# The first load of the expanded taps moved from the sync engine's queue to ScalarE's

**Trace summary.** One profiled execution on the slowest core, in us unless ns is written; L12 is line 12 of the kernel. 1 busy time (PEld: TensorE's weight loads), 2 busy tenths in 40 slices (PEclk: granted clock), 3 DMA queues, 4 the chain that ended last, 5 costly groups with the idle time before them and its releaser, 6 DMA issues.

```text
span 213.1 us, 4943 instructions; the slowest of 8 cores (211.2 to 213.1 us)
## 1 busy us (share of the span) xinstructions
PE 206.0 (97%) x1967; PEld 169.6 (80%) x1967; DVE 180.0 (84%) x371; ACT 151.3 (71%) x220; POOL 31.9 (15%) x44
## 2 busy tenths in 40 slices
PE   7799979999999999999999999999899999999995
PEld 6798869888989889998444444788788888888885
DVE  6588899999999889997898984999999979992084
ACT  2488899999998994562069669999759959921400
POOL 3022388700000000000005004101000300110110
PEclk9999999999999999999999999999999999999999
DMA  5999998794788001564427978996685450081073
GB/s 104 278 330 316 334 330 286 219 240 155 246 253 230 17 0 31 218 226 121 122 78 139 206 196 121 214 258 207 113 264 212 55 141 4 0 136 64 0 105 98
DMA packets 11782, 35.53 MB, mean 167 GB/s; under 512 B 1616, under 2 KB 2384, under 8 KB 9616
## 3 DMA queue, kind: packets, MB, share of 16 engines
q1 hardware_dynamic: 9216, 30.34, 45.6%
q0 software_dynamic: 2256, 4.76, 15.5%
q10 hardware_dynamic: 288, 0.13, 0.2%
HBM read 27.36 MB, written 7.86 MB: 165 GB/s over the span
## 4 chain that ended last, share of the span: by engine, by line
PE 54%; issue 12%; DMA 12%; DVE 10%; ACT 9%; POOL 1%; SPq 1%; DVEq 0%; POOLq 0%; ACTq 0%
PE C L1333 7%; DMA out<-T 6%; PE Y L1418 5%; PE Y L1518 5%; PE Y L1422 5%; PE Y L1437 5%; PE Y L1519 5%; PE Y L1520 5%; DMA out<-xres 3%; DMA T<-tconv 3%; PE C L1356 3%; PE C L1518 2%; PE C L1519 2%; PE C L1520 2%; ACT junk L552 2%
## 5 line engine op out<-in xcount | busy, mean ns | idle before, releaser
L1418 PE MATMUL Y<-h,W 128*128 128x256 f16 (+1 forms) x208 | 55.4, 297 | 0.6 <-DVE xres L999 0.4
L1422 PE MATMUL Y<-h,W 128*128 128x256 f16 (+1 forms) x208 | 55.3, 296 | 0.0
L524 POOL DMA_DIRECT2D out<-T x14 | 12.1, 863 | 149.5 <-ACT T L630 138.4
L552 ACT ACTIVATE junk<-raw 128x2048 bf16<-128x2048 f32 x16 | 30.6, 1910 | 3.1 <-DMA raw<-wt 2.8
L1333 PE MATMUL C<-T,xh 128*128 128x256 f16 (+1 forms) x336 | 29.3, 246 | 1.3 <-issue 0.4
L1437 PE MATMUL Y<-h,W 128*128 128x256 f16 (+1 forms) x208 | 29.9, 297 | 0.0
L1333 PEld LDWEIGHTS C<-T,xh 128*128 128x128 f16 x336 | 26.3, 98 | 3.9 <-DVE xf L869 1.3
L1418 PEld LDWEIGHTS Y<-h,W 128*128 128x128 f16 x208 | 20.3, 97 | 7.7 <-DVE xres L999 0.6
L1437 PEld LDWEIGHTS Y<-h,W 128*128 128x128 f16 x208 | 20.1, 98 | 7.4
L1422 PEld LDWEIGHTS Y<-h,W 128*128 128x128 f16 x208 | 20.3, 98 | 6.7
L1518 PE MATMUL Y<-xf,W 128*128 128x256 f16 x88 | 24.0, 273 | 0.6 <-DVE W L899 0.6
(11 more groups left out here) (219 smaller groups left out, 474.4 us busy)
## 6 DMA issues: line engine op xcount, KB each, us to landing
raw<-wt SPq DMA_DIRECT2D x16, 1024.0 KB, 10.2
xres<-xr SPq DMA_DIRECT2D x16, 256.0 KB, 5.9
out<-xres SPq DMA_DIRECT2D x15, 256.0 KB, 3.5
xf<-xc SPq DMA_DIRECT2D x7, 516.0 KB, 10.4
out<-T POOLq DMA_DIRECT2D x14, 256.0 KB, 5.7
T<-tconv SPq DMA_DIRECT2D x2, 384.0 KB, 7.5
xf<-xc SPq DMA_DIRECT2D x2, 258.0 KB, 6.3
cw_sb<-cw SPq DMA_DIRECT2D x1, 144.0 KB, 2.3
```

Of the source, the lines that this page charges most:

```text
L552: nc.scalar.activation(junk[:, 0:n], x, ACT.Abs, scale=times, accum_out=col).then_inc(x_sum, 1)
L1418: nc.tensor.matmul(o, w0, hh, start=kb == 0, stop=False)
L1422: nc.tensor.matmul(o, w1, hh, start=False, stop=False)
```

**Starting point.**

| | before |
|---|---|
| time, median of 3 runs | 214.87 us (214.72 to 215.81) |
| time of the profiled execution | 215.47 us |
| its span (slowest core, of 211.2 to 213.1) | 213.1 us |
| TensorE matmul busy | 206.0 us (97%) |
| VectorE busy | 180.0 us (84%) |
| ScalarE busy | 151.3 us (71%) |
| chain that ended last: DMA `T<-tconv` | 3% of the span |

**Task.**

```python
def cond(x, c, weight, c_weight, bias):           # x (32, 128, 2048)
    out = lax.conv_general_dilated(x, weight, window_strides=(1,), padding=[(4, 4)],
                                   dimension_numbers=('NCH', 'OIH', 'NCH'), feature_group_count=4)
    return out + jnp.einsum('nd,od->no', c, c_weight)[:, :, None] + bias[None, :, None]

def ffn(x, W_base, b_base, lora_A, lora_B, router_W, router_b, domain_prior, active):
    y = jnp.einsum('bth,oh->bto', x, W_base) + b_base          # 2048 x 2048 weights
    z = jnp.einsum('bth,erh->bter', x, lora_A[active])
    contribs = jnp.einsum('bter,eor->bteo', z, lora_B[active]) * 2.0
    logits = jnp.einsum('bth,eh->bte', x, router_W) + router_b
    alpha = softmax(log(domain_prior[active] + 1e-12) + logits[..., active])
    return y + jnp.einsum('bteo,bte->bto', contribs, alpha)

return x + ffn(cond(x, ...), ...)
```

**Patch.** The first half of `tconv` is no longer issued by the sync engine as its fourth load. ScalarE issues it on its own queue, as the first instruction of its program, ahead of the activation that brings in its table. The loads behind it on the sync engine (piece 2's, piece 0's, the second half of the taps, and so on) are each issued one place earlier. Who waits for what is unchanged, and so are all bytes.

```diff
             sp.dma_start(cw_sb[:, :], cw).then_inc(in_cw, 16)
             sp.dma_start(ctx_in[:, :], ctx_w).then_inc(in_ctx, 16)
             load_x(1)
-            load_t(0)
             load_x(2)
             load_x(0)
             load_t(1)
@@
         @block.scalar
         def _(act):
 
+            act.dma_start(T32[:, 0:2, :], tconv[:, 0:2, :]).then_inc(in_T[0], 16)
             act.wait_ge(ones_made, 1)
             nc.scalar.activation(junk[:, 0:1], ones[:, 0:1], ACT.Abs).then_inc(x_sum, 1)
```

**Forecast.** TensorE was taken to bound the kernel, its start waiting on a load; 0.62 us of waiting removed less some 0.2 us lost later gave 0.4 us, 214.87 - 0.4 = 214.5 us, between 213.7 and 215.5 us.

**After the run.** The kernel now needs 1.5% more time.

The changed kernel takes 218.49 us (median of 10 runs, 217.40 to 218.97) against 214.98 us for the kernel before (10 runs, 214.59 to 215.98). The ratio is 1.0146, 95% interval 1.0121 to 1.0172: slower, by about 3.1 us.

The account below looks back on a forecast made before the run.

Parts of the forecast that it names:

- It removes at most the 0.62 us: Before the first float32 convolution, TensorE waits 0.62 us for the taps' first half; issuing it earlier saves at most that.
- If piece 1 comes no later, the start moves to about 7.8 us.: With piece 1, next ahead of the convolution, no later, the first float32 convolution starts at about 7.8 instead of 8.44 us.
- the sum: Whole kernel: 0.62 us gained at the start less some 0.2 us lost further on gives 0.4 us, or 0.2%.
- The queues moved only 64 GB/s from 3.0 to 4.5 us, so the second half lands earlier too.: Second half of the taps, awaited 0.91 us by ScalarE until 12.34 us, should land about half a microsecond earlier.
- The way to a slower end: Condition load about 2 us late behind 384 KB at 196 GB/s; context at 6.9 us, start 0.9 us late, 215.8 us.
- The slack of 0.5 + 0.62 us: TensorE ahead of the first float32 convolution: 0.5 us without work before piece 1's bound, 0.62 us waiting for taps.

**Why the prediction was wrong.**

Forecast were 214.5 us, between 213.7 and 215.5 us, with a chance of 0.80 on a change within 0.5%; measured were 218.49 us against 214.98 us, a ratio of 1.0146. The main cause: the 384 KB of taps, issued as ScalarE's first instruction at 0.73 us, go ahead of the 130 KB that carry the condition vector, and delay the 144 KB for the bound of the taps' weights, issued in the same moment. On the slowest core the condition was read at 6.8 us instead of 4.2 us, TensorE stood idle for 1.9 us (bound) and 0.8 us (condition), and the matmuls behind that took up to 1.7 times as long. The first float32 matmul began at 10.97 us instead of 8.44 us, and from the first float16 product to the end it was 199 us in both kernels.

- **"It removes at most the 0.62 us" of waiting for the taps.** Right: the wait is gone. But this is all that there was to win, and the load that had been waited for had simply been the last of four (bound, condition, piece 1, taps); another of the four took its place.
- **"If piece 1 comes no later, the start moves to about 7.8 us."** This step failed: the sum put the delay of the loads that the taps now precede at nothing, and looked at piece 1 alone. Piece 1 was read at up to 9.0 us instead of 6.7 us, the condition at up to 7.0 us instead of 4.5 us and the bound at up to 5.3 us instead of 3.3 us; what TensorE then waited for was the bound and, on the slowest core, the condition. With only half of the bytes put ahead the condition was read at up to 5.5 us and the kernel took 216.82 us; with the taps issued after the condition had landed, the condition and piece 1 came nearly in time again. With the load issued 0.3 us later, behind the bound's and ahead of the condition's, the bound came within 0.6 us of its time, the condition up to 3.1 us late, and the kernel still took 218.83 us. So the delay follows the place in the line of issue.
- **"The queues moved only 64 GB/s from 3.0 to 4.5 us, so the second half lands earlier too."** The low rate was read as spare capacity, though the same row had the DMA engines at 0.80 of their time. In the changed kernel this stretch moved 257 GB/s, but the one before it 116 instead of 196 and the one behind it 170 instead of 234: by 9.0 us the slowest core had moved 1.60 MB before and 1.64 MB after, so the change reordered the bytes. ScalarE took up the second half of the taps at 12.88 us on the slowest core after, against 12.34 us on the slowest before; on that latter core itself it came at 11.82 us, half a microsecond earlier as forecast, but the float32 matmuls ahead of its use started there at 9.54 instead of 8.44 us. The Trainium skill, "DMA: Bandwidth & Descriptors", section "Rules for kernel authors", says that spreading transfers over several issuing engines does not raise the bandwidth, since they all use the same 16 DMA engines; this trace agrees, with 1.60 and 1.64 MB.
- **The way to a slower end: the condition 2 us late, the start 0.9 us late, 215.8 us.** The mechanism was the one that happened on the slowest core, with a chance of only 0.08 on any end slower by over 0.5%; its price was too low. The condition came 2.6 us later and not 2.0. The slack of 0.5 + 0.62 us, TensorE's waits for piece 1's bound and for the taps, was used up, as said. But from the start of context (the small product of the condition vector) to the first float32 matmul TensorE then needed 3.51 us without a wait (7.46 to 10.97 us), where it had needed 3.58 us of which 1.10 us were those two waits (4.86 to 8.44 us): 1.0 us more, for which the sum had no term. Together 2.6 - 1.1 + 1.0 = 2.5 us, the delay that was measured.
- **What was not in the sum at all: the slower matmuls.** That 1.0 us is context at 2.07 us instead of 1.43 us and the fillers, of which 11 took 1.33 us instead of 0.77 us, after the idle stretches. With 28 more filler matmuls in the changed kernel its loads were nearly as late, but context was back at 1.11 to 1.16 us and the kernel took 216.47 us, 0.44% over the kernel before instead of 1.46%. How much of these two thirds is the price of idling is not separated: the condition also came 0.3 us earlier on the mean of the cores, and context was faster than in most cores of the kernel before. With 20 fillers fewer in the unchanged kernel the same slow matmuls appeared with loads at most 0.4 us later (11 fillers in 1.33 us), and its time, 0.14% more and uncertain by 0.37%, shows no price for them.

The other part of the change, that the sync engine's loads each move up one place, is not the cause: with it kept and only the taps issued later, the bound, the condition and piece 1 were read at 2.9-3.7, 3.6-4.5 and 5.3-7.0 us, against 2.9-3.3, 3.4-4.5 and 5.6-6.7 us before. (That kernel was slower still, 223.93 us, because its taps, issued at 4.49 us behind 2.7 MB of other loads, came only at 14.7 us.) Nor is it ScalarE's table load, which the change puts 0.44 us later: with the taps' load issued 0.3 us later it began at 0.73 us again, and the kernel took 218.83 us.

Open is why the same 384 KB cost less at the head of the sync engine's queue (216.74 us, condition read at 5.9 us at the latest) than on ScalarE's (218.49 us, 7.0 us). The bytes ahead of the condition are the same. A sharing of the engines by the two queues could explain it, but no run here isolates that, and the run with the taps issued at 4.49 us, which landed about 10 us later, does not look like an even turn. The Trainium skill, "DMA: Bandwidth & Descriptors", section "Queues, rings and completion order", states that each DMA engine takes turns between the queues it has work for, a packet at a time.

The record shows where a part of the difference lies. With the taps on ScalarE's queue the cores of each pair 0-1, 2-3, 4-5 and 6-7 ended 1.1 to 4.0 us apart, 2.0 us in the mean of 12 executions, and which of the two was late changed from one execution to another; in the profiled one the condition was read at 5.5 to 5.6 us on the even cores and at 6.4 to 7.0 us on the odd ones. With the taps at the head of the sync engine's queue the pairs were 0.9 us apart in the mean, and 0.8 us in the kernel before. The time counts the slowest core, so it counts the late core of a pair. Why the pair splits is not shown.

**What to carry to other kernels.**

When a load is moved ahead of others, list everything that it now precedes and ask what hangs behind each: a load with a chain of work behind it (condition, copy, context, fillers, bound: 4.2 us on the slowest core here, from the copy at 6.79 us to the first float32 matmul at 10.97 us) belongs ahead of a larger one whose data are used at once. The last load to land is waited for, but the one to bring forward may be none at all, as the bytes needed before the first real matmul are the same in any order. And an idle stretch of TensorE at the start is to be priced with the slower matmuls that follow, not only with its own length: they made 1.0 us of the 2.5 us on the slowest core, and more fillers there brought the loss from 1.46% to 0.44%.

**What the runs showed of the hardware.**

- A load issued late on the other queue did not overtake. Issued at 4.49 us on ScalarE's queue, with 2.7 MB issued before it on the sync engine's, 384 KB took about 10 us to land; issued at 0.73 us they took 4.6 us. The place in time counted roughly across both queues.
- A DMA issue written behind an activation did not wait for it to run: in the kernel with the taps' load behind ScalarE's first activation it went out at 1.03 us, while ScalarE's table load ran from 0.73 to 2.01 us with the activation behind it.
- Matmuls of the start ran at two rates under a granted clock shown as 1.00. On the slowest cores 11 fillers took 1.33 us (121 ns each) after idle stretches in the changed kernel, 0.77 us (70 ns) in the kernel before. In the run whose taps came at 14.8 us, TensorE stood idle for 5.9 us, the granted clock fell to 0.50 (1.2 GHz), and there the granted clock does show it, core 4:

```profile
13.00:15.00 2.00, 0.23 (x1) 0.23 (x2) 0.00 (x0) 0.19 (x1) 0.00 (x0) 0.50 1.00 349
15.00:17.00 2.00, 2.00 (x6) 1.64 (x7) 1.12 (x2) 1.91 (x4) 0.00 (x0) 0.50 1.03 309
```

  There the float32 matmuls up to 18.8 us took 634 ns in the median against 370 ns in the kernel before. On core 1 the longest took 741 ns in the changed kernel against 491 ns before. That the slow rate of the first 12 us is the same 1.2 GHz is inferred from these durations and not shown, as the granted clock stands at 1.00 there. The Trainium skill, "TensorE: Matmul & The Clock Gate", section "Part 1: The HAM clock gate (the "warmup" mystery)", states that the throttled state is the default and that activity releases it; the run with more fillers agrees, with 1.16 us for the context against 2.07 us.
